# An audio tower's second expert layer: the capacity search taken out of the routing pass and done one round per tile inside the experts pass

**Trace summary.** The page is one execution under the profiler, slowest core; times in us unless marked ns, Lnnn a source line. Parts: engine busy times, 40 slices in busy tenths (PEclk is TensorE's granted clock), DMA queues, the critical chain, the costliest instruction groups (busy, mean ns, idle before and its releaser), DMA issues. The chain is left out here.

```text
span 4862.3 us, 78117 instructions
## 1 busy us (share of the span) xinstructions
PE 3444.7 (71%) x22417; PEld 2449.5 (50%) x22418; DVE 2746.0 (56%) x6196; ACT 1878.4 (39%) x3711; POOL 677.0 (14%) x666
## 2 busy tenths in 40 slices
PE   3997888857888862588888859999737750029940
PEld 2665555533333322355555548888726640029940
DVE  3666888888999986477777632222146527002222
ACT  1111222218888862255555425555312210015520
POOL 1000000000000000023233210000047400230024
PEclk9998555555555555699999979999967655559975
DMA  2111111110011002322222221111244331321134
GB/s 82 47 44 36 38 34 35 34 35 27 28 33 33 28 28 84 136 68 71 73 72 72 63 48 47 48 47 48 38 118 123 109 89 75 50 65 49 51 90 134
DMA packets 334105, 295.38 MB, mean 61 GB/s; under 512 B 152769, under 2 KB 303984, under 8 KB 333381
## 3 DMA queue, kind: packets, MB, share of 16 engines
q1 hardware_dynamic: 292277, 244.05, 17.3%
q0 software_dynamic: 36864, 37.31, 3.2%
q10 hardware_dynamic: 4880, 13.03, 0.7%
HBM read 159.51 MB, written 133.97 MB: 60 GB/s over the span
## 5 line engine op out<-in xcount | busy, mean ns | idle before, releaser
L2340 PE MATMUL experts_ps_o<-weights_w,experts_gT 128*128 x2424 | 447.6, 335 | 0.0
L2380 ACT ACTIVATE experts_gT<-experts_ps_h,experts_w1s 128x128 f32<-128x128 f32 x1212 | 335.3, 375 | 288.8 <-PE experts_ps_h L2331 288.8
L2340 PEld LDWEIGHTS experts_ps_o<-weights_w,experts_gT 128*128 128x128 f32 x2424 | 388.3, 190 | 24.4
L2446 DVE TENSOR_TENSOR experts_out<-experts_ps_o,weights_b 128x192 f32<-128x192 f32 x202 | 72.3, 358 | 570.5 <-PE experts_ps_o L2340 570.5
L2441 DVE COPY experts_w1s<-weights_w 128x1158 f32 x202 | 154.6, 765 | 377.4 <-ACT experts_gT L2380 192.4
L2373 ACT ACTIVATE experts_xT<-experts_ps_x,weights_gb 128x128 f32<-128x128 f32 x404 | 163.3, 455 | 515.0 <-PE experts_ps_x L2317 515.0
L1942 DVE TENSOR_REDUCE fattn_top<-fattn_ps_s 125x4 f32<-125x1000 f32 x192 | 230.5, 1201 | 161.0 <-PE fattn_ps_s L1641 158.3
L2327 PE MATMUL experts_ps_h<-experts_xT,experts_w1s 128*128 128x128 f32 x2424 | 308.5, 277 | 0.0
L1818 ACT ACTIVATE fattn_pT<-fattn_ps_t 125x1000 f32<-125x1000 f32 x192 | 192.9, 1004 | 252.7 <-PE fattn_ps_t L1649 252.6
L2327 PEld LDWEIGHTS experts_ps_h<-experts_xT,experts_w1s 128*128 128x128 f32 x2424 | 289.0, 193 | 0.6
L870 DVE TENSOR_REDUCE quant_row_max<-quant_ps_s 125x4 f32<-125x1000 f32 x192 | 229.6, 1196 | 70.8 <-PE quant_ps_s L796 70.8
(11 more groups left out here) (427 smaller groups left out, 7365.3 us busy)
## 6 DMA issues: line engine op xcount, KB each, us to landing
experts_x<-slotted SPq DMA_DIRECT2D x202, 96.0 KB, 1.9
slot_out<-experts_out SPq DMA_DIRECT2D x202, 96.0 KB, 1.6
qk<-quant_qk SPq DMA_DIRECT2D x32, 375.0 KB
isoft_qk<-qk SPq DMA_DIRECT2D x32, 375.0 KB
hxl<-fattn_ax SPq DMA_DIRECT2D x32, 375.0 KB
fattn_cx<-hxl SPq DMA_DIRECT2D x32, 375.0 KB
weights_w<-in_w SPq DMA_DIRECT2D x16, 579.0 KB, 12.5
weights_w<-in_w SPq DMA_DIRECT2D x16, 576.0 KB, 13.4
```

The lines of the kernel that those rows point to most:

```text
L2340: last = nc.tensor.matmul(ps_o[:, r.u, 0:D], gT[:, r.u, i, :], w2[:, bass.ds(e, 1), i, :].squeeze(1), start=(i == 0), stop=(i == HC - 1))
L2380: last = nc.scalar.activation(gT[:, r.u, i, :], ps_h[:, r.u, i % 2, at:at + SLOTS], ACT.Gelu, bias=w1s[:, r.u, W1_BIAS + i:W1_BIAS + i + 1])
```

**Old kernel.**

| what | value |
|---|---|
| time, median of 3 runs | 4861.14 us (4858.63 to 4865.66) |
| the profiled execution's own time | 4864.32 us |
| its span, first to last instruction | 4862.3 us |
| mean granted TensorE clock | 0.736 of full speed |
| busy: PE, DVE, ACT, POOL | 71%, 56%, 39%, 14% of the span |

**Reference program.**

```python
capacity = int(1.25 * N / E)                                   # N = 8000, E = 8
probs = softmax(xf @ switch_w + switch_b)
prob_max, routes = max(probs, -1), argmax(probs, -1)
sort_idx = lexsort((-prob_max, routes))
rank = ...                                                     # a token's place among those of its expert
keep = rank < capacity
h = gelu(einsum('ecd,edf->ecf', buf[:E], w1) + b1[:, None, :])
o = einsum('ecf,efd->ecd', h, w2) + b2[:, None, :]
y = where(keep[:, None], o[routes, dest_c], xf)
out = y * prob_max[:, None]
```

**Change tried.** The search, the ties and the factors leave the routing pass. A new class `Threshold` keeps their tiles through both passes and has the same instructions cut into 35 steps (`k` from 0 to 34). In step `a` of the experts pass, behind its other work of that step, VectorE does step `k = a` and PE the product of step `k = a-1`. The products go to `ps_r`, a new PSUM tile. Rounds stand in steps 0 to 28, ties and factors in the steps up to 34, so the depth given to `rows_deep` becomes 38 and 38 steps of PE and VectorE are written out instead of 2. The routing pass stores the slots alone; SyncE stores the two halves of the factors at the end of the experts pass, after the last tile's output has landed.

```diff
+class Threshold:
...
+    def on_tensor(self, pe, keep, ps, k):
+        if k <= BITS:
+            pe.wait_ge(self.reached_ready, k + 1)
+            nc.tensor.matmul(ps[0:TR, 0], keep["onesb"][0:TR, 0:TR], self.reached_b[0:TR], start=True, stop=True)\
+                .then_inc(self.counted, 1)
+        elif k == BITS + 1:
+            pe.wait_ge(self.ties_ready, 1)
+            nc.tensor.matmul(ps[0:TR], keep["tri"][0:TR, 0:TR], self.ties[0:TR], start=True, stop=True)\
+                .then_inc(self.low_ps, 1)
+        elif k == BITS + 2:
...
+    def on_vector(self, dve, ch, ps, k):
+        if 1 <= k <= BITS + 1:
+            dve.wait_ge(self.counted, k)
+        if 1 <= k <= BITS:
+            ch.link(nc.vector.scalar_tensor_tensor(self.candidate[0:TR], ps[0:TR, 0], cap, self.candidate[0:TR],
+                                                   ALU.is_ge, ALU.mult))
+            ch.link(nc.vector.tensor_tensor(self.threshold[0:TR], self.threshold[0:TR], self.candidate[0:TR], ALU.max))
+            ch.link(nc.vector.tensor_scalar(self.bit[0:TR], self.bit[0:TR], 0.5, None, ALU.mult))
+        if k < BITS:
+            ch.link(nc.vector.tensor_tensor(self.candidate[0:TR], self.threshold[0:TR],
+                                            self.bit[0:TR].to_broadcast([TR, EXPERTS]), ALU.add))
+            self.reach(ch, self.candidate, ALU.is_ge)
...
+    def store(self, sp, io):
+        sp.wait_ge(self.factors_ready, 1)
+        for n in range(2):
+            sp.dma_start(io["weights"].rearrange("b p c -> p b c")[:, :, 2 * n:2 * n + 2],
+                         self.factors[0:TR, n].rearrange("p (b t) -> p b t", t=2)).then_inc(self.stored, 16)
+        sp.wait_ge(self.stored, 32)
...
-def experts_pass(nc, io, keep, weights, tiles, source, choices):
+def experts_pass(nc, io, keep, weights, tiles, source, choices, search=None):
...
+        ps_r = c.ps("ps_r", [128, NT, EXPERTS])
+        DEEP = 3 if search is None else BITS + 10
...
+            else:
+                search.store(sp, io)
...
-            def step(a, r, b1):
+            def step(a, r, b1, *rest):
                 if a is not None:
                     turn(a)
                 if r is not None:
                     hidden(r)
                 if b1 is not None:
                     output(b1, expert(b1))
-
-            rows_deep(pe, step, 3, tiles)
+                if search is not None and a is not None and isinstance(a.b, int) and a.b > 0:
+                    search.on_tensor(pe, keep, ps_r, a.b - 1)
+
+            rows_deep(pe, step, DEEP, tiles)
...
+                if search is not None and a is not None and isinstance(a.b, int):
+                    search.on_vector(dve, search_chain, ps_r, a.b)
...
-            sp.wait_ge(out_ready, 2)
+            sp.wait_ge(out_ready, 1)
             sp.dma_start(io["slots"].rearrange("b p c -> p b c")[:, :, 0:2],
                          slots[0:TR].rearrange("p (b t) -> p b t", t=2)).then_inc(stored, 16)
-            for n in range(2):
-                sp.dma_start(io["weights"].rearrange("b p c -> p b c")[:, :, 2 * n:2 * n + 2],
-                             factors[0:TR, n].rearrange("p (b t) -> p b t", t=2)).then_inc(stored, 16)
-            sp.wait_ge(stored, 48)
+            sp.wait_ge(stored, 16)
...
-            with pe.Fori(0, BITS) as j:
-                count(j)
-            count(BITS)
-            rk_ties.products(nc, pe, keep, ties[0:TR], 0)
...
+            search.prepare(ch)
             rk.finish(nc, dve, ch, 0)
```

More of the change, by code:

```diff
@@ L2447, in step @@
                         .then_inc(out_done, 1)
-            rows_deep(dve, step, 10 if placed else 3, tiles)
+                if search is not None and a is not None and isinstance(a.b, int):
+                    search.on_vector(dve, search_chain, ps_r, a.b)
+            search_chain = Chain(dve, search.steps) if search is not None else None
+            rows_deep(dve, step, 10 if placed else DEEP, tiles)
 def memory_pass(nc, io, keep):
@@ L2935, in _, with route_one_pass @@
                     norm_apply(nc, dve, h4[:, b % 2], x5[:, b % 2], ln2, b).then_inc(x5_ready, 1)
-def route_one_pass(nc, io, keep, expert_weights):
+def route_one_pass(nc, io, keep, expert_weights, search):
     with ExitStack() as stack:
@@ L2946, in route_one_pass @@
         logits = c.sb("logits", [128, NT, EXPERTS])
-        probs = c.sb("probs", [128, NT, EXPERTS])
+        probs = search.probs
         work = c.sb("work", [128, NT, EXPERTS])
-        hot = c.sb("hot", [128, NT, EXPERTS])
+        hot = search.hot
         mask = c.sb("mask", [128, NT, EXPERTS], BF16)
-        ties = c.sb("ties", [128, NT, EXPERTS], BF16)
-        best = c.sb("best", [128, NT])
+        best = search.best
         first = c.sb("first", [128, NT])
-        kept = c.sb("kept", [128, NT])
-        factors = c.sb("factors", [128, 2, NT])
         slot_f = c.sb("slot_f", [128, NT])
@@ L3036, in _ @@
-            with dve.Fori(0, BITS) as j:
-                sc = Chain(dve, steps)
-                sc.start(j * 6)
-                sc.link(nc.vector.tensor_tensor(candidate[0:TR], threshold[0:TR], bit[0:TR].to_broadcast([TR, EXPERTS]),
-                                                ALU.add))
-                reach(candidate[0:TR], ALU.is_ge, j, sc)
-                sc.link(nc.vector.scalar_tensor_tensor(candidate[0:TR], ps_count[0:TR], float(CAPACITY), candidate[0:TR],
-                                                       ALU.is_ge, ALU.mult))
-                sc.link(nc.vector.tensor_tensor(threshold[0:TR], threshold[0:TR], candidate[0:TR], ALU.max))
-                sc.link(nc.vector.tensor_scalar(bit[0:TR], bit[0:TR], 0.5, None, ALU.mult))
@@ L3046, in _ @@
-            sc = Chain(dve, steps)
-            sc.start(BITS * 6)
-            reach(threshold[0:TR], ALU.is_gt, BITS, sc)
-            ch.link(nc.vector.tensor_copy(above[0:TR], ps_count[0:TR]))
-            ch.link(nc.vector.tensor_tensor(logits[0:TR], probs[0:TR], by_expert(threshold[0:TR]), ALU.is_equal))
-            nc.vector.tensor_tensor(ties[0:TR], logits[0:TR], hot[0:TR], ALU.mult).then_inc(rk_ties.mask_ready, 1)
-            rk_ties.finish(nc, dve, ch, 0)
-            ch.link(nc.vector.tensor_tensor(logits[0:TR], rk_ties.rank[0:TR], by_expert(above[0:TR]), ALU.add))
@@ L3055, in _ @@
-            ch.link(nc.vector.scalar_tensor_tensor(logits[0:TR], logits[0:TR], float(CAPACITY), ties[0:TR],
-                                                   ALU.is_lt, ALU.mult))
-            ch.link(nc.vector.tensor_tensor(work[0:TR], work[0:TR], logits[0:TR], ALU.add))
-            ch.link(nc.vector.tensor_reduce(kept[0:TR], work[0:TR], AX.X, ALU.add))
-            ch.link(nc.vector.tensor_tensor(factors[0:TR, 0], best[0:TR], kept[0:TR], ALU.mult))
-            nc.vector.tensor_tensor(factors[0:TR, 1], best[0:TR], factors[0:TR, 0], ALU.subtract).then_inc(out_ready, 1)
+            search.prepare(ch)
@@ L3206, in audio_tower @@
             weights = ExpertWeights(nc, layer, 1)
-            route_one_pass(nc, io, keep, weights)
-            experts_pass(nc, io, keep, weights, TILES1, "x5", 1)
+            search = Threshold(nc, layer)
+            route_one_pass(nc, io, keep, weights, search)
+            experts_pass(nc, io, keep, weights, TILES1, "x5", 1, search)
         output_pass(nc, io)
```

96 lines of the change are left out of this document (74 added, 22 removed).

**Outcome.** New time over old: 0.9822, so faster.

The changed kernel takes **4775.21 us** (median of 4, 4770.46 to 4786.81) against 4863.40 of before beside it (4858.63 to 4868.04): ratio 0.9822, 95% interval [0.9802, 0.9843]. The same file run again beside the experiments took 4760.53 us (4755.90 to 4766.82), ratio 0.9802 [0.9787, 0.9817]. The forecast of 4766 lies between the two.

A forecast was written before the change was run, and what follows sets the result against it. Passes run serially, the search bound by the VectorE-PE round trip and the tile loop by PE. Routing -123.0, stores +20.7, semaphores +0.7 and tile loop +6.5 sum to -95.1 us, giving 4766 us, range 4754 to 4782.

The forecast's parts named there:

- Routing pass: Routing pass: search gone, slots stored alone behind the expert weights' load, so the sends begin 123.0 us earlier (127.9 at most).
- one queue's order: Routing pass: descriptors of one ring go in order, so the slots' store waits behind the weights on SyncE's queue; gives 123.0 us.
- End: End of the experts pass: two factor stores in the open add 20.7 us, one more semaphore-clearing block 0.7 us.
- Tile loop: Second layer's tile loop: rounds add 5.9 us, ties 0.6 us, together 6.5 us (3.1 to 15).
- the larger holds: Tile loop: of VectorE's 4.78 us and PE's 4.71 us the larger sets the period, 0.21 us more per tile, 28 times.
- VectorE's deadline of 4.78 us: Tile loop: VectorE's copy of `w1s` must end before PE's next `hidden`, so the period is at least 4.78 us.
- the load of the expert's number: Tile loop, VectorE: the sequencer's load between the search's last cast and the copy, 0.63 us (ends 0.30 and 0.88).
- a count: Tile loop, PE: each round's weight load and 8 columns add 0.14 us a step (ends 0.09 and 0.18).
- VectorE becomes the bound: Tile loop rival: expert loads hide behind nothing, 5.73 us a step, 32 us in 28 tiles, 4792 us; chance 8%.
- The clock falls: Tile loop rival: waits for the late copy keep PE at 1.2 GHz through 35 steps, 4892 us; chance 3%.
- Written-out code starves: Tile loop rival: PE waits for instructions in 38 straight steps, 0.6 us a step, 4787 us; chance 3%.
- Stores hidden: End rival: factor stores hidden or cheaper behind the last tile, up to 20.7 us less, 4746 us; chance 2%.

The follow-up runs named there:

- without rounds: Changed kernel with its 38 written-out steps kept but search, ties and factors left out, capacity not applied: 4755.63 us, ratio 0.9793 against the kernel before.
- the hardware loop: Changed kernel with the rounds of tiles 2 to 27 in a hardware loop of two tiles, 12 steps written out: 4767.14 us, ratio 0.9812.

**Why the prediction was right, and where it was not.**

**Routing pass: the size right, the reason not.** The slots' store was issued 27.9 us into the pass, 27.8 forecast, and the sends began 124.9 us earlier, 123.0 forecast. That the store waits behind the weights is what the strip shows, and the run without the load ahead of it confirms it (39.5). What I gave as the likely reason, one queue's order, does not carry it: from another queue it waited the same. The sends gained 1.9 us over the forecast, mostly because the store took 15.1 us from its issue and not 16.8; alone it takes 10.6, not 11.8.

**End: right.** 20.8 us against 21.4 for two stores in the open and a semaphore block.

**Tile loop: the sum near, the step wrong.** It grew by 7.2 and 9.5 us, 6.5 forecast. The step that failed is "the larger holds": VectorE's deadline of 4.78 us was to set the period. The copy ended 4.39 us after the add and not 4.60; 0.28 us passed from the add to the search, not 0.41, and 0.56 for the load of the expert's number, not 0.63 (the round, 2.78 us, was as forecast). PE set the period, at 4.64 to 4.67 us, and a count cost it 0.07 to 0.10 us, not 0.14, although its weight load takes 133 to 137 ns: part of it lies under the products. With late loads taken away, the rounds and all of the written-out code cost 3.3 us. The other 3.9 (6.2 in the first profile) go with PE's waits for x, which stood nowhere in the sum. I had read the tile loop on VectorE and PE and not on SyncE's queue, where a load issued 1.2 to 1.6 us after an add has under a microsecond to spare. Two errors of opposite sign gave a sum close to the forecast, and that is luck.

What makes single loads late can be read from the traces, though no run tested it alone. An instruction queue moves packets of 16 KB, 14 between the first and the last add of the changed kernel (13 in its second profile), 13 without rounds, 5 with the hardware loop, none in the kernel before. In the first profile, from the first add on, 113 of the 132 transfers of x had no such packet beside them, and all of these landed within 2.0 us. The other 19 had one, and 11 of them took 2.1 to 3.6 us, among them one for each of the eight waits of PE. The six waits for x that the second profile names, the three without rounds and the two with the hardware loop each have their packet as well. So written-out steps bring instruction packets, and a load of x that meets one is late; no run took the packets away and left the rest.

**The rivals.** *VectorE becomes the bound* did not come true here, and did in part in the hardware loop. *The clock falls* did not: 1.00, even where PE stood idle for some 0.4 us in each tile of 5.25. The Trainium skill ("TensorE: Matmul & The Clock Gate", A second HAM failure mode) warns of small pauses between groups of products; the trace does not agree for these 0.4 us. *Written-out code starves* came true in small: 3.0 us without rounds, through loads of x and not through waits of PE for instructions, where 0.6 us a step were priced. *Stores hidden* is false here and possible elsewhere in the loop, once x is early.

**Left open:** why the sends differ by up to 10 us between executions of kernels that leave them alone.

**What to carry to other kernels.**

Work that only waits on a round trip is cheaper under a stretch where its engines idle for another reason (the sends) than spread over a loop in which its engine has a deadline in each tile. Before adding to a loop, read the queue that feeds it as well as the engines: a load that stands behind a store of the same step has the margin of that store's producer, and it is that margin which a longer or less regular step eats first. A store of thousands of small pieces should start where every later load has more than its length to spare.

**What the runs showed of the hardware.**

A transfer issued later can be held up by an earlier one even from another queue. With the weights moving on SyncE's queue, 41 of the 4000 pieces of ScalarE's store moved from 4021.25 to 4026, and the rest only as the weights ended, at 4027.0 (sends at 43.8 against 44.1). A load of x behind such a store took 6.5 us from issue to use (median landing 1.9), because five of its sixteen shares were late; the last of these landed 1.6 us ahead of the store's last. The Trainium skill ("DMA: Bandwidth & Descriptors", Queues, rings and completion order) says that an engine takes turns between queues packet by packet. The trace agrees for the load of x in that its last shares did not wait for the end of the store; the turn came some 3 to 4 us late.

A store of 4000 pieces over 125 partitions lands in five shares, where a transfer of 128 rows lands in sixteen.

The issue of a second small-piece store holds the issuing queue: 7.96 us for two in a row on SyncE, 12.4 and 10.0 on ScalarE beside the sends, and 0.29 us each where 51 us or more lay between them.
